# First attention on byte-quantised operands in other PSUM banks, layernorm 2 rows only centred, and batch two's first attention set between the main products

**Trace summary.** The page is one execution under the profiler, slowest core; times in us unless marked ns, Lnnn a source line. Parts: engine busy times, 40 slices in busy tenths (PEclk is TensorE's granted clock), DMA queues, the critical chain, the costliest instruction groups (busy, mean ns, idle before and its releaser), DMA issues.

```text
span 115.9 us, 1803 instructions
## 1 busy us (share of the span) xinstructions
PE 108.3 (93%) x623; PEld 89.4 (77%) x625; DVE 73.9 (64%) x213; ACT 66.1 (57%) x123; POOL 77.8 (67%) x79
## 2 busy tenths in 40 slices
PE   5999997797999999999999999999999997999990
PEld 5986864385968899867877999987788885888890
DVE  0379989999679835367899145009545917985431
ACT  4444798199983486394767564339984406344200
POOL 3099449908788784999959204999999993666000
PEclk9999999999599999999999999999999999999999
DMA  2899999997930000300000000000000000000242
GB/s 83 259 336 324 423 411 424 397 411 223 433 127 0 6 3 0 90 0 0 0 0 0 6 0 6 0 0 0 6 0 0 0 0 0 0 0 6 90 181 91
DMA packets 4185, 12.57 MB, mean 108 GB/s; under 512 B 592, under 2 KB 848, under 8 KB 3664
## 3 DMA queue, kind: packets, MB, share of 16 engines
q1 hardware_dynamic: 4176, 12.45, 28.8%
HBM read 11.40 MB, written 1.05 MB: 107 GB/s over the span
## 4 chain that ended last, share of the span: by engine, by line
PE 35%; POOL 29%; ACT 9%; DVE 9%; DMA 7%; issue 5%; SPq 4%; DVEq 0%; POOLq 0%; ACTq 0%
POOL ctx_l L339 9%; POOL cT_l L339 7%; DMA ctx<-in_ctx 7%; PE bank L965 6%; PE bank L967 5%; PE bank L966 5%; PE bank L1044 4%; ACT cu L455 4%; POOL weff_l L339 3%; POOL prod L367 3%; POOL weff L357 3%; PE bank L1060 2%; POOL rstd L315 2%; PE bank L1127 2%; PE bank L1059 2%
## 5 line engine op out<-in xcount | busy, mean ns | idle before, releaser
L315 POOL TENSOR_TENSOR rstd<-ve,mhalf 128x1 f32<-128x1 f32 (+2 forms) x12 | 8.6, 721 | 12.0 <-DVE ve L689 10.3
L475 ACT ACTIVATE y<-res,nb,rstd 128x512 f32<-128x512 f32 x12 | 9.5, 812 | 11.2 <-DVE nb L749 11.2
L754 DVE TENSOR_TENSOR yT_l<-bank,yT_h 128x512 fp32r<-128x512 f32 x12 | 8.0, 687 | 8.7 <-ACT yT_h L493 8.7
L339 POOL TENSOR_TENSOR cT_l<-cT,cT_h 128x512 fp32r<-128x512 f32 x8 | 10.2, 1298 | 0.0
L339 POOL TENSOR_TENSOR ctx_l<-ctx,ctx_h 128x512 fp32r<-128x512 f32 x8 | 10.1, 1307 | 0.0
L367 POOL TENSOR_TENSOR prod<-y,u_bc 128x512 f32<-128x512 f32 x4 | 5.2, 1292 | 6.5 <-ACT prod L518 6.5
L493 ACT CAST yT_h<-bank 128x512 fp32r<-128x512 f32 x12 | 6.7, 584 | 4.7 <-PE bank L1044 4.7
L1044 PE MATMUL bank<-ident,y 128*128 128x128 f32 x48 | 7.5, 289 | 1.1 <-ACT y L475 1.0
L1044 PEld LDWEIGHTS bank<-ident,y 128*128 128x128 f32 x48 | 5.8, 146 | 3.1 <-ACT y L475 2.4
L675 DVE BATCH_NORM_STATS2 st<-res 128x6 f32<-128x512 f32 x12 | 8.1, 686 | 0.1
L1127 PE MATMUL bank<-yT_h,m_h 128*128 128x256 f32 x32 | 8.1, 287 | 0.0
(11 more groups left out here) (180 smaller groups left out, 345.4 us busy)
## 6 DMA issues: line engine op xcount, KB each, us to landing
ctx<-in_ctx SPq DMA_DIRECT2D x4, 512.0 KB, 8.7
cT<-in_ctxT SPq DMA_DIRECT2D x2, 1024.0 KB, 6.0
wq<-in_wq SPq DMA_DIRECT2D x4, 256.0 KB, 5.0
wk<-in_wk SPq DMA_DIRECT2D x4, 256.0 KB, 5.6
x<-in_x SPq DMA_DIRECT2D x2, 512.0 KB, 7.2
wT<-in_wT SPq DMA_DIRECT2D x1, 1024.0 KB, 12.2
w1T<-in_w1T SPq DMA_DIRECT2D x1, 1024.0 KB, 16.8
out<-res SPq DMA_DIRECT2D x3, 256.0 KB, 2.0
```

Of the source, the lines that this page charges most:

```text
L315: nc.gpsimd.tensor_tensor(rstd[:, i:i + n], ve[:, i:i + n], mhalf[:, 0:n], ALU.pow)\
L339: nc.gpsimd.tensor_tensor(lo, raw, hi.bitcast(F32), ALU.subtract).then_inc(S[lo_sem], 1)
L475: nc.scalar.activation(y[t][:], res[:, t, :], ACT.Identity, bias=nb[:, YT[ln] + t:YT[ln] + t + 1], scale=rstd[:, ln + t:ln + t + 1]).then_ ...
L754: tt(yT_l[:, :, t, :], bank[t][:].rearrange("p (k t) -> p k t", k=KT), yT_h[:, :, t, :].bitcast(F32), ALU.subtract).then_inc(S["yT_lo"], 1)
```

**Old kernel.**

| | before |
|---|---|
| median of 3 runs | 118.55 us (117.64 to 120.12) |
| the profiled execution's own time | 117.73 us |
| its span in the trace | 115.9 us |
| TensorE matmuls busy | 108.3 us, 93% |
| GpSimd busy | 77.8 us, 67% |
| VectorE busy | 73.9 us, 64% |
| ScalarE busy | 66.1 us, 57% |
| DMA moved | 12.57 MB |
| chain of waits that ended last | PE 35%, POOL 29%, ACT 9%, DVE 9%, DMA 7% |
| first transpose of the router (hb) on TensorE starts at | 48.85 us |

**Reference program.**

```python
x = x + L0_xattn(layernorm(x), ctx)   # q1, q2 = clip(round(v / s + z), 0, 255) - z, both scaled back; matmul(q1, q2)
x = x + L0_ffn(layernorm(x))          # h = relu(LN(x @ gw1.T + gb1)); gates = h @ gw2.T + gb2; top 2 of 8 experts, softmax,
                                      # experts over capacity dropped; main = x @ weight.T; plus rank-16 LoRA per expert
x = x + L1_xattn(layernorm(x), ctx)   # Q = x Wq.T + bq; K = ctx Wk.T + bk; softmax(Q K.T / sqrt(512)) @ ctx
x = x + L1_ffn(layernorm(x))          # x @ W.T + bias + sum_e coeffs_e * scales_e * (x A_e.T) B_e.T
```

**Modification.** ScalarE writes the scaled rows and half of the context as bytes (`U8`), VectorE scales the other half; the clamp and the rounding by a magic number go, and the offset 128 is taken off with the write to bf16. The row transposes are bf16, the row sums come from `accum_out` instead of TensorE. The first attention writes to banks 4 and 5. LN2 rows are written as -512 times the centred row, with the sum of the row from `accum_out`; the factor -rstd/512 is applied to the router's input and in `x2`. Statistics of batch two's input rows come earlier; its transposes, column sums and products stand between main products. The query bias, the last bias rows, and the context transfers stand elsewhere. ScalarE adds the row sum (`add_row_sum`).

```diff
-        cu = [sb(f"cu{b}", [P, CT, D]) for b in range(BATCH)]
-        q_h = [sb(f"q_h{b}", [P, KT, SEQ], F32R, place[f"cu{b}"]) for b in range(BATCH)]
-        q_l = [sb(f"q_l{b}", [P, KT, SEQ], F32R, place[f"cu{b}"] + KT * SEQ * 4) for b in range(BATCH)]
+        q_h = [sb(f"q_h{b}", [P, KT, SEQ], F32R) for b in range(BATCH)]
+        q_l = [sb(f"q_l{b}", [P, KT, SEQ], F32R) for b in range(BATCH)]
+        cu = [sb(f"cu{b}", [P, CT, D], U8, place[f"q_h{b}"]) for b in range(BATCH)]
         y = [sb(f"y{t}", [P, D]) for t in range(NT)]
         qt = [sb(f"qt{t}", [P, D]) for t in range(NT)]
+        xu = [sb(f"xu{t}", [P, D], U8, place[f"qt{t}"]) for t in range(NT)]
+        aq = [sb(f"aq{t}", [P, D], BF16, place[f"qt{t}"] + D) for t in range(NT)]
...
-        AQT_BANK = (4, 5)
-        SB_BANK = (6, 0)
-        C_BANK, U_BANK = 1, 6
-        LA_BANK = (7, 6)
+        AQT_BANK = (4, 7, 4, 4)
+        SB_BANK = (6, 7)
+        OUT_BANK = (5, 4, 5, 4)
+        YT2_BANK = (5, 4, 2, 3)
+        C_BANK, U_BANK = 4, 7
+        LA_BANK = (6, 7)
...
+        pairs = [bank[i][:].bitcast(BF16).rearrange("p (h k t) -> p h k t", h=2, k=KT) for i in AQT_BANK]
+        turned = [pairs[t][:, t == NT - 1] for t in range(NT)]
+
+        def ln_bank(ln, t):
+            return bank[YT2_BANK[t] if ln == LN2 else t]
+
+        def la_cols(t):
+            return bank[LA_BANK[t // 2]][:, t % 2 * SEQ:t % 2 * SEQ + LA]
...
             context(0)
             context(1)
             rows(1)
+            sp.dma_start(la[:], la_d).then_inc(S["d_la"], 16)
...
             sp.wait_ge(S["u_done"], 1)
+            sp.dma_start(cT[0][:], ctxT_d[:, 0]).then_inc(d_cT[0], 16)
             sp.wait_ge(S["vq_ready"], 1)
-            for b in range(BATCH):
-                sp.dma_start(cT[b][:], ctxT_d[:, b]).then_inc(d_cT[b], 16)
+            sp.dma_start(cT[1][:], ctxT_d[:, 1]).then_inc(d_cT[1], 16)
...
-                pool.wait_ge(S["cr_ready"], i + 1)
-                nc.gpsimd.tensor_scalar(cq[:, b, rows], cu[b][:, rows], 1.0, -(MAGIC + MID), ALU.mult, ALU.add)\
+                pool.wait_ge(S["ctx_v" if i in (1, 2) else "ctx_u"], (1, 1, 2, 2)[i])
+                nc.gpsimd.tensor_scalar(cq[:, b, rows], cu[b][:, rows], 1.0, -MID, ALU.mult, ALU.add)\
                     .then_inc(S["cq_ready"], 1)
...
             inverse_root(LN1, TPB)
             ctx_integers(0)
             ctx_integers(1)
+            inverse_root(LN1 + TPB, TPB)
+            ctx_integers(2)
+            low("la_hi", 1, "la_lo", la_l[:], la[:], la_h[:])
+            ctx_integers(3)
             bias_rows(2)
             add_bias_rows(2)
-            inverse_root(LN1 + TPB, TPB)
-            bias_rows(3)
-            add_bias_rows(3)
+            wT_low(0)
+            wT_low(1)
+            wT_low(2)
             inverse_root(LN2, TPB)
-            low("la_hi", 1, "la_lo", la_l[:], la[:], la_h[:])
-            wT_low(0)
-            ctx_integers(2)
-            ctx_integers(3)
-            for k in range(1, KT):
-                wT_low(k)
+            wT_low(3)
             inverse_root(LN2 + TPB, TPB)
...
+            bias_rows(3)
+            add_bias_rows(3)
             low("eb_hi", 1, "eb_lo", eb_l[:, 0, :], eb[:, 0, :], eb_h[:, 0, :])
             inverse_root(4 * NT, NT)
...
-                nc.scalar.activation(qt[t][:], x[:, t, :], ACT.Relu, bias=aff[:, t:t + 1], scale=rstd[:, t:t + 1])\
+                nc.scalar.activation(xu[t][:], x[:, t, :], ACT.Identity, bias=aff[:, t:t + 1], scale=rstd[:, t:t + 1])\
                     .then_inc(S["x_u"], 1)
...
+            def aqT_evac_pair():
+
+                act.wait_ge(S["aqT_done"], NT)
+                act.wait_ge(S["l0_done"], TPB)
+                nc.scalar.copy(aqT[:], pairs[NT - 1]).then_inc(S["aqT_ready"], 1)
...
+            def centred(t):
+
+                act.wait_ge(S["x1_ready"], t + 1)
+                nc.scalar.activation(y[t][:], res[:, t, :], ACT.Identity, bias=xsum[:, t:t + 1], scale=-float(D))\
+                    .then_inc(S["y_ready"], 1)
+
+            def add_row_sum(t):
+
+                act.wait_ge(S["sa_ready"], 1)
+                act.wait_ge(S["y_ready"], t + 1)
+                act.wait_ge(S["nrs_ready"], t + 1)
+                nc.scalar.activation(res[:, t, :], res[:, t, :], ACT.Identity, bias=sa[:, t:t + 1]).then_inc(S["sa_added"], 1)
...
             act.wait_ge(S["consts"], 1)
+            rows_scaled(0)
             ctx_scaled(0)
-            ctx_scaled(1)
-            rows_scaled(0)
             rows_scaled(1)
-            m_high(0)
-            m_high(1)
-            act.wait_ge(S["id_ready"], 4)
             aqT_evac(0)
             aqT_evac(1)
-            m_high(2)
+            act.wait_ge(S["d_la"], 16)
+            nc.scalar.copy(la_h[:], la[:]).then_inc(S["la_hi"], 1)
+            m_high(0)
+            ctx_scaled(3)
+            centred(0)
+            m_high(1)
+            yT_evac(LN2, 0)
+            centred(1)
+            act.wait_ge(S["d_wT"], 16)
+            wT_high(0)
+            yT_evac(LN2, 1)
+            wT_high(1)
             rows_scaled(2)
             rows_scaled(3)
-            act.wait_ge(S["d_la"], 16)
-            nc.scalar.copy(la_h[:], la[:]).then_inc(S["la_hi"], 1)
-            ctx_scaled(2)
-            ctx_scaled(3)
-            rows(LN2, 0)
-            rows(LN2, 1)
-            act.wait_ge(S["d_wT"], 16)
-            wT_high(0)
-            aqT_evac(2)
-            yT_evac(LN2, 0)
-            yT_evac(LN2, 1)
-            aqT_evac(3)
+            wT_high(2)
             act.wait_ge(S["u_done"], 1)
             nc.scalar.copy(u_bc[:], bank[U_BANK][:]).then_inc(S["u_sb"], 1)
+            m_high(2)
+            aqT_evac_pair()
+            wT_high(3)
             m_high(3)
-            for k in range(1, KT):
-                wT_high(k)
+            centred(2)
             act.wait_ge(S["d_a"], 16)
             act.wait_ge(S["l0_done"], NT)
-            for r in range(RT):
-                nc.scalar.copy(ea_h[:, r, :], ea[:, r, :]).then_inc(S["ea_hi"], 1)
-            tmp_evac(0)
-            rows(LN2, 2)
-            rows(LN2, 3)
-            tmp_evac(1)
+            nc.scalar.copy(ea_h[:, 0, :], ea[:, 0, :]).then_inc(S["ea_hi"], 1)
+            centred(3)
+            nc.scalar.copy(ea_h[:, 1, :], ea[:, 1, :]).then_inc(S["ea_hi"], 1)
             yT_evac(LN2, 2)
             yT_evac(LN2, 3)
+            tmp_evac(0)
+            tmp_evac(1)
...
+            for t in range(NT):
+                add_row_sum(t)
             ctx_high(0)
...
-            def l0_round(t):
+            def l0_integers(t):
+
                 dve.wait_ge(S["x_u"], t + 1)
-                ts(qt[t][:], qt[t][:], QMAX, MAGIC, ALU.min, ALU.add).then_inc(S["aq_ready"], 1)
-
-            def ctx_round(i):
+                ts(aq[t][:], xu[t][:], MID, None, ALU.subtract, ALU.add, accum_out=aqsum[:, t:t + 1])\
+                    .then_inc(S["aq_ready"], 1)
+
+            def ctx_levels(i):
+
                 b, rows = half[i]
-                dve.wait_ge(S["ctx_u"], i + 1)
-                ts(cu[b][:, rows], cu[b][:, rows], QMAX, MAGIC, ALU.min, ALU.add).then_inc(S["cr_ready"], 1)
+                dve.wait_ge(d_ctx[i], 16)
+                ts(cu[b][:, rows], ctx[:, b, rows], con[:, 1:2], V("zero")[:, 1:2], ALU.mult, ALU.add)\
+                    .then_inc(S["ctx_v"], 1)
...
-            def row_sums(t):
-                dve.wait_ge(S["sa_done"], t + 1)
-                ts(sa[:, t:t + 1], bank[AQT_BANK[t % 2]][:, D - 1:D], N2, con[:, 7:8], ALU.mult, ALU.add)\
-                    .then_inc(S["sa_read"], 1)
+            def row_sums():
+                dve.wait_ge(S["aq_ready"], NT)
+                ts(sa[:], aqsum[:], N2, con[:, 7:8], ALU.mult, ALU.add).then_inc(S["sa_ready"], 1)
...
-                stt(res[:, t, :], bank[t][:], S12, res[:, t, :], ALU.mult, ALU.add).then_inc(S["x1_ready"], 1)
+                stt(res[:, t, :], bank[OUT_BANK[t]][:], S12, res[:, t, :], ALU.mult, ALU.add, accum_out=xsum[:, t:t + 1])\
+                    .then_inc(S["x1_ready"], 1)
...
+            def row_scale(t):
+
+                dve.wait_ge(S["rstd_ready"], ROOTS[LN2][t])
+                ts(nrs[:, t:t + 1], rstd[:, LN2 + t:LN2 + t + 1], -1.0 / D, None, ALU.mult).then_inc(S["nrs_ready"], 1)
...
             weights_low(0)
             weights_low(1)
             constants()
             l0_stats(0)
+            l0_stats(1)
+            moments((LN1 + 0, LN1 + 1))
             weights_low(2)
             bias_product()
             dve.wait_ge(S["consts"], 1)
             l0_affine(0)
             weights_low(3)
-            ctx_round(0)
-            ctx_round(1)
-            l0_round(0)
-            l0_round(1)
-            l0_stats(1)
+            l0_integers(0)
+            ctx_levels(1)
+            l0_integers(1)
+            l0_stats(2)
+            l0_stats(3)
+            moments((LN1 + 2, LN1 + 3))
+            ctx_levels(2)
+            base(0)
+            x1(0)
+            base(1)
```

(204 more changed lines are left out.)

**After the run.** The kernel now needs 2.4% more time.

The changed kernel takes 120.92 us (median of 4, 119.98 to 121.48) against 118.14 us of the kernel before with one more execution; the ratio is 1.0236, with a 95% interval of 1.0186 to 1.0285. It is slower, by 1.9 to 2.9%, so whether by more than 2% isn't settled. Ratios leave out executions over 1.5% above the fastest of their kernel, taken as a slower state; where a median does so too, the median of all stands beside it.

What follows compares the result with a forecast made beforehand. TensorE and GpSimd's in-order list were taken to carry the time; most of TensorE's early gain is lost waiting at the router. LN3 0.9 us earlier on GpSimd, with a little less low clock: 118.55 - 0.9 gives 117.7 us, range 115.3 to 120.2.

Steps and rivals of the forecast that it cites:

- The early part: On TensorE up to the third main product: first attention about 2.5 us sooner, third main product reached 3 to 5 us early.
- GpSimd keeps most of it: On GpSimd's in-order list: LN2 root about 1 us earlier, 1.96 us of bias rows nearly absorbed, router about 0.9 us earlier.
- The wait at the router: At the router's first transpose: TensorE arrives early and waits 3 to 5 us.
- The query bias behind the router: In TensorE's dense run of folds and LoRA: 1.3 us added, of which perhaps 0.7 us falls into router waits.
- The sum: At LN3: GpSimd 0.9 us earlier, TensorE's side 0.3 us; 118.55 - 0.9, with a little less low clock, gives 117.7 us.
- a little less low clock: On TensorE: the closing term of the sum, given no size of its own.
- the rival sentence: At the new hole before the router: TensorE's clock drops to half under the folds, 120.5 us; slower by over 2% 0.23.
- The low clock of the kernel before: On TensorE in the 7 us from 30 us: granted 0.82 of full clock, about 1.3 us lost.

**Why the prediction was wrong.**

**The main cause.** The changed kernel is slower because TensorE's clock falls to half behind a new hole ahead of the router. TensorE stood idle from 42.3 to 47.0 us and then ran at clock 0.50 until 55.6 us. With 19 unused products put into that hole, and nothing else changed, the clock stayed at 1.00 and the kernel took 116.81 us instead of 120.92 us. That is level with the kernel before the change or slightly below it (ratio 0.9887, interval 0.9772 to 1.0002).

**The early part: right in direction, too small in size.** I expected the first attention about 2.5 us sooner and TensorE at the third main product 3 to 5 us early. The first attention's products start at 18.68 us instead of 21.12 us, 2.4 us sooner. The last part of the third main product starts at 41.95 us after and 48.62 us before, 6.7 us early. How this divides among bytes, bf16 transposes, free banks and the interleaved attention of batch two, no run shows.

**GpSimd keeps most of it: right.** I expected GpSimd's inverse root of LN2 for batch two about 1 us earlier and the router's root 0.9 us earlier, because GpSimd's list is in order and now has the last bias rows between them. Measured: 38.45 to 36.96 us and 46.51 to 44.91 us, so 1.5 and 1.6 us; GpSimd's former idle time absorbed the bias rows. The router's last variance was ready at 41.6 us; the root ran 3.3 us later, behind GpSimd's other work. With the bias rows put into the 5.0 us for which GpSimd stood idle earlier, the root ran at 42.79 us, the hole shrank from 4.7 to 2.6 us, and the kernel took 116.9 us (median of the 4 executions within 1.5% of the fastest; 118.23 us over all 10).

**The wait at the router: inside the forecast, in part by luck.** I forecast 3 to 5 us and 4.7 us were measured. But my own terms, 3 to 5 us early less 0.9 us at the router, give a wait of 2.1 to 4.1 us. The measured terms are 6.7 us early and a router that starts 1.85 us earlier; both were larger than forecast.

**The query bias behind the router: its size nearly right, its absorption not.** I counted 1.3 us, of which 0.7 us would fall into waits. At full clock it takes 1.11 us of TensorE (48.05 to 49.16 us with the hole filled), and it seems that almost none was absorbed: from the router's transpose to the first LN3 root that run needs 9.67 us and the kernel before 8.68 us. At half clock it takes 2.1 us (48.83 to 50.97 us).

**The sum took the wrong side.** I wrote that LN3 moves 0.9 us earlier on GpSimd and 0.3 us on TensorE's side, and took off 0.9 us. The first LN3 root needs both sides, and before the change they were ready 0.15 us apart (57.38 and 57.53 us), so these terms give 0.3 to 0.45 us. With the hole filled GpSimd's side came 1.67 us earlier (55.86 us) and TensorE's side set the root, 0.94 us earlier (56.59 us). That the forecast of 0.9 us agrees with this is luck.

**The step that failed: the clock.** The sum ended "with a little less low clock", since the gaps before 30 us would close. They closed, and the clock from 17 to 37 us was 1.00. But I had a wait of 3 to 5 us in the same sum and priced it as idle time alone. That is the step that failed: behind this wait came 8.6 us of work at half clock, which the sum had at nothing. It was the rival sentence that said what would follow, half clock under the folds and 120.5 us, and the result was 120.92 us. The account in the traces, up to the first LN3 root: the router's transpose 1.85 us earlier, the longer way at full clock, mostly the query bias, 1.0 us (9.67 - 8.68), the low clock 3.95 us (13.62 - 9.67), together 3.1 us later, and the span grew by 3.1 us.

**The low clock of the kernel before was priced too high.** I read 0.82 in the 7 us from 30 us as 1.3 us lost. Later executions of that kernel at a mean clock of 1.00 took 117.32 to 118.22 us and those at 0.985 took 118.09 to 118.37 us: about half a microsecond between the means. In one trace, that of the kernel before with four sums added on GpSimd from 45 us on, the clock was 1.00 from 17 to 37 us, and the last part of the third main product still started at 48.95 us, no earlier than the 48.62 us with the low clock.

**Is the hole enough by itself?** Four sums on GpSimd ahead of the router's root of the kernel before made a hole of 2.3 us there. The clock fell to 0.50 for 3.4 us, and the kernel took 121.64 us against 118.15 us without the sums. So the fall isn't peculiar to the changed kernel. Most of the loss in that run is the delay on GpSimd, 2.97 of 4.17 us at the LN3 root.

**What stays open.** How long the clock stays low wasn't settled. It was low for 10.2 us in the changed kernel (hole of 4.7 us, and 1.4 of the 10.2 us lie in it), for 6.8 us with the bias rows put early (2.6 us), for 3.4 us in the kernel before with the four sums (2.3 us), and for 3.4 us with the bias rows early and the query bias put into the hole as well (about 1.7 us left; that kernel took 115.6 us, 115.92 us over all its executions). Each is one trace. The length may not be set by the hole alone: the ten executions of the kernel with the hole of 2.6 us have mean clocks from 0.956 to 0.985.

**What to carry to other kernels.**

When a dense engine gets ahead of an in-order list on another one, look for where it will wait, and price the wait twice: the idle time, and the work behind it at half clock. Work taken off the front is worth only what the next joint passes on; here GpSimd's 5.0 us of idle time stood ahead of the list that held up the router, and the 2 us of bias rows belonged there. A cheap test for the clock is to fill the hole with products nobody reads: if the time falls though nothing starts earlier, the clock was the price.

**What the runs showed of the hardware that was not expected.**

- The clock can fall after TensorE is busy again. With the hole of 2.6 us TensorE restarted at 44.9 us, and the granted clock was 0.97 up to 46.9 us and then 0.50; in the kernel before with a hole of 2.3 us it was 0.94 for 1.2 us and then 0.50.
- With the hole of 4.7 us the clock fell in the hole, and then stayed at 0.50 through 8.6 us in which TensorE was fully busy (47.0 to 55.6 us).
- A hole of about 1.7 us was followed by 3.4 us at 0.50, while the scattered gaps of the kernel before, the longest 0.9 us between 17 and 30 us, were followed by low clock only in some executions: the granted clock was 0.82 from 30 to 37 us in one trace and 1.00 in that of the same kernel with sums added on GpSimd later on.
- A conversion on GpSimd from bytes costs the same as from float: 1.04 us is the median of four for 128x1024 into bf16, after and before; one of the four from bytes took 1.48 us.
